# Graph layers on one core: the h and z stores moved within a Sync turn, edge loads split into 96 rows and one, accumulators cleared in pieces

**Profiler page.** How to read it: one execution, slowest core, us unless ns; L and a number is a source line. 1 busy time by engine, 2 the same in 40 slices (tenths; PEclk the granted TensorE clock), 3 DMA queues, 4 the chain that set the end, 5 groups by cost and what they waited for, 6 DMA issues and landing times. The chain is left out here.

```text
span 6684.5 us, 118960 instructions
## 1 busy us (share of the span) xinstructions
PE 4921.5 (74%) x24993; PEld 3856.0 (58%) x24993; DVE 4272.9 (64%) x12481; ACT 3860.7 (58%) x10736; POOL 4579.6 (69%) x4731
## 2 busy tenths in 40 slices
PE   1366666666666666888888888886888888888886
PEld 0255555555555555666666666664666666666664
DVE  4333343333333345888788878874888888888887
ACT  1444444444444435777777777764666666666664
POOL 1477666666666646777777777773777777777774
PEclk9977887778777787999999999997999999999998
DMA  4555555555555544555555555553555555555554
GB/s 144 158 170 162 157 155 158 154 151 153 154 158 156 153 123 115 151 149 149 151 150 149 149 151 150 149 148 87 147 145 144 145 147 147 147 145 146 146 145 113
DMA packets 657343, 980.53 MB, mean 147 GB/s; under 512 B 174523, under 2 KB 505914, under 8 KB 656444
## 3 DMA queue, kind: packets, MB, share of 16 engines
q0 software_dynamic: 225792, 629.71, 35.0%
q1 hardware_dynamic: 431238, 347.99, 16.5%
HBM read 788.14 MB, written 189.07 MB: 146 GB/s over the span
## 5 line engine op out<-in xcount | busy, mean ns | idle before, releaser
L1131 POOL DMA_INDIRECT slots<-z_tab,rec x3136 | 3048.8, 972 | 965.2 <-issue 932.1
L1304 PE MATMUL pair<-slots,onehot 128*128 128x260 f32 (+1 forms) x9408 | 2633.2, 422 | 156.8 <-DMA slots<-h_tab,rec 121.9
L1304 PEld LDWEIGHTS pair<-slots,onehot 128*128 128x128 f32 x9408 | 1842.6, 206 | 515.6 <-issue 247.5
L1164 ACT ACTIVATE onehot<-lanes,rec 128x128 f32<-128x128 f32 x4704 | 1495.1, 389 | 1046.6 <-PE pair L1304 1034.6
L1131 POOL DMA_INDIRECT slots<-h_tab,rec x1568 | 1505.2, 960 | 702.2 <-issue 443.1
L1488 DVE SCALAR_TENSOR_TENSOR acc<-pair,rec,acc 128x260 f32 (+1 forms) x2352 | 1030.6, 478 | 953.8 <-PE pair L1304 888.7
L1595 DVE TENSOR_TENSOR slots<-slots,ps_w 128x1040 f32<-128x1040 f32 x784 | 941.5, 1222 | 84.7 <-PE ps_w L1381 72.2
L1352 PE MATMUL ps_x<-w_self_neigh,er_x 128*64 128x128 f32 x6272 | 840.7, 284 | 87.8 <-ACT w_self_neigh L1176 87.4
L1167 ACT ACTIVATE onehot<-onehot,one_c 128x512 f32<-128x512 f32 x1176 | 848.7, 722 | 38.2
L1352 PEld LDWEIGHTS ps_x<-w_self_neigh,er_x 128*64 128x64 f32 x6272 | 695.2, 141 | 207.3 <-ACT w_self_neigh L1176 165.9
L827 PE MATMUL pair<-ident,er_x 128*128 128x128 f32 x396 | 109.7, 432 | 757.3 <-ACT er_x L786 757.3
(11 more groups left out here) (222 smaller groups left out, 5649.4 us busy)
## 6 DMA issues: line engine op xcount, KB each, us to landing
z_tab<-node_z SPq DMA_DIRECT2D x396, 132.0 KB
node_in<-hin_tab SPq DMA_DIRECT2D x398, 128.0 KB
slots<-z_tab,rec POOLq DMA_INDIRECT x3136
node_lhs<-x_tab SPq DMA_DIRECT2D x200, 128.0 KB
out<-wz SPq DMA_DIRECT2D x199, 128.0 KB
node_in<-x_tab SPq DMA_DIRECT2D x198, 128.0 KB
x_tab<-node_in SPq DMA_DIRECT2D x198, 128.0 KB, 2.3
hin_tab<-er_x SPq DMA_DIRECT2D x198, 128.0 KB
```

The costliest lines, as they stand in the source:

```text
L1131: pool.indirect_dma_start(slots[:, k, t, 0:width], None, table, bass.IndirectOffsetOnAxis(ap=rec[:, c, t:t + 1], axis=0),).then_inc(s["row ...
L1164: nc.scalar.activation(onehot[:, b, t, :], lanes[:, :], ACT.Abs, bias=rec_f[:, c, col:col + 1]).then_inc(s["wz0"], 1)
L1304: last = T.matmul(banks[(QUADS * c + q) % BANKS][:, 0:cols_in], onehot[:, b, t, :], slots[:, k, q * QT + t, 0:cols_in], start=(t == 0), st ...
```

**Old kernel.**

| | before |
|---|---|
| time, median of 3 | 6689.53 us (6681.51 to 6690.01) |
| profiled execution | 6686.42 us, span 6684.5 us |
| TensorE busy | 4921.5 us (74%) |
| VectorE busy | 4272.9 us (64%) |
| ScalarE busy | 3860.7 us (58%) |
| GpSimd busy | 4579.6 us (69%) |
| gathers of the mean stage (GpSimd) | 1568, 960 ns each |
| gathers of the attention stages | 3136, 972 ns each |
| bytes moved | 980.53 MB, mean 147 GB/s |

**Computes.**

```python
h = jnp.maximum(_layernorm(x, axis=-1), 0.0)
# layer 0: mean over incoming edges
neigh_sum = jax.ops.segment_sum(h[src], dst, num_segments=12500)
deg = jax.ops.segment_sum(jnp.ones((200000,)), dst, num_segments=12500)
x = x + (h @ W_self.T + b_self) + (neigh_sum / jnp.maximum(deg, 1.0)[:, None]) @ W_neigh.T
h = jnp.maximum(_layernorm(x, axis=-1), 0.0)
# two attention layers, each
z = (h @ W).reshape(n, 4, 64)
e = leaky_relu(sum(z * al)[src] + sum(z * ar)[dst], 0.2)
ex = jnp.exp(e - segment_max(e, dst)[dst])
h = elu(segment_sum(z[src] * (ex / segment_sum(ex, dst)[dst]), dst) + h + b)
# result
x = x + h
```

**Change tried.** Sync stores h and z of turn n at the end of turn n's own moves instead of at the start of the next. The two loads of 97 rows of edge words become one of 96 rows and one of one row each. The accumulators are cleared by ScalarE (two quarters) and VectorE (two quarters) at halves 10 and 12 of the preparation instead of by one GpSimd memset. The attention turns' `attend` waits for a semaphore of VectorE's own earlier operation and increments a counter.

```diff
+        EVEN = whole // 16 * 16
+        CUT = ACC_TILES // 4 * AW
...
-                pool.wait_ge(s_ev, EDGE_STEPS + 2)
-                pool.wait_ge(s_eT, 2 * CT + 1)
-                pool.wait_ge(s_estore, 48)
-                pool.wait_ge(s_pen, 16 * HEADS)
-                pool.memset(accf, 0.0).then_inc(s_xz, 1)
...
-                    sp.dma_start(d_i[0:whole, 1:CE + 1], dst[0:whole * CE].rearrange("(c e) -> c e", e=CE)).then_inc(s_eload, 16)
+                    sp.dma_start(d_i[0:EVEN, 1:CE + 1], dst[0:EVEN * CE].rearrange("(c e) -> c e", e=CE)).then_inc(s_eload, 16)
+                    sp.dma_start(d_i[EVEN:whole, 1:CE + 1], dst[EVEN * CE:whole * CE]
+                                 .rearrange("(c e) -> c e", e=CE)).then_inc(s_eload, 16)
...
-                    sp.dma_start(s_i[0:whole, :], src[0:whole * CE].rearrange("(c e) -> c e", e=CE)).then_inc(s_eload, 16)
+                    sp.dma_start(s_i[0:EVEN, :], src[0:EVEN * CE].rearrange("(c e) -> c e", e=CE)).then_inc(s_eload, 16)
+                    sp.dma_start(s_i[EVEN:whole, :], src[EVEN * CE:whole * CE]
+                                 .rearrange("(c e) -> c e", e=CE)).then_inc(s_eload, 16)
...
-                sp.wait_ge(s_xz, 1)
+                sp.wait_ge(s_xz, 4)
...
+                def cleared(part):
+                    nc.scalar.activation(accf[:, part * CUT:(part + 1) * CUT], zero_c[:, 0:1].broadcast_to([P, CUT]),
+                                         ACT.Copy).then_inc(s_xz, 1)
+
                 for i in range(HALVES):
                     t0 = i % 2 * HALF
+                    if i in (10, 12):
+                        if i == 10:
+                            act.wait_ge(s_eT, 2 * CT + 1)
+                            act.wait_ge(s_ev, EDGE_STEPS + 2)
+                            act.wait_ge(s_estore, 48)
+                            act.wait_ge(s_pen, 16 * HEADS)
+                        cleared((i - 10) // 2)
...
                 for i in range(8, HALVES):
+                    if i == 10:
...
+                        V.memset(accf[:, 2 * CUT:3 * CUT], 0.0).then_inc(s_xz, 1)
+                    if i == 12:
+                        V.memset(accf[:, 3 * CUT:], 0.0).then_inc(s_xz, 1)
                     half_stats(i)
...
-            def attend(dve, n, tiles):
+            def attend(dve, n, tiles, tail=False):
                 V = nc.vector
+                if not tail:
+                    dve.wait_ge(s["rescaled"], n + 1)
+                    dve.sem_inc(dve_turn, 1)
...
-                        def node_moves(n, first=False, last=False):
-                            if first:
-                                tiles = slot_tiles(sp, 0, 2 * PAIRS)
-                            else:
-                                tiles = slot_tiles(sp, PAIRS * n - PAIRS, (2 if last else 3) * PAIRS)
-                                h_z_store(sp, n - 1, tiles[0:PAIRS])
-                                tiles = tiles[PAIRS:]
+                        def node_moves(n, last=False):
+                            tiles = slot_tiles(sp, PAIRS * n, (1 if last else 2) * PAIRS)
                             x1_store(sp, n, tiles[0:PAIRS])
                             sp.wait_ge(s["node_xout"], 16 * PAIRS * n + 16 * PAIRS)
                             if not last:
                                 x1_load(sp, tiles[PAIRS:])
+                            h_z_store(sp, n, tiles[0:PAIRS])
...
-                            h_z_store(sp, NCH - 1, slot_tiles(sp, PAIRS * (NCH - 1), PAIRS))
```

More of the change, by code:

```diff
@@ L544, in _ @@
                                       sq.rearrange("p (h t) -> p h t", h=HEADS)[:, :, 0])
-                dve.wait_ge(s_eload, 112)
+                dve.wait_ge(s_eload, 144)
                 step = [0]
@@ L667, in _ @@
                 for i in range(8, HALVES):
+                    if i == 10:
+                        dve.wait_ge(s_eT, 2 * CT + 1)
+                        dve.wait_ge(s_ev, EDGE_STEPS + 2)
+                        dve.wait_ge(s_estore, 48)
+                        dve.wait_ge(s_pen, 16 * HEADS)
+                        V.memset(accf[:, 2 * CUT:3 * CUT], 0.0).then_inc(s_xz, 1)
+                    if i == 12:
+                        V.memset(accf[:, 3 * CUT:], 0.0).then_inc(s_xz, 1)
                     half_stats(i)
@@ L1078, in _ @@
                             if not gat and c >= SLOTS:
-                                node_moves(c - SLOTS, first=(c == SLOTS))
+                                node_moves(c - SLOTS)
                             if gat and c >= 2:
@@ L1754, in _ @@
                         for i in range(2):
-                            attend(dve, i, [DONE - 1 + i + m for m in range(PAIRS)])
+                            attend(dve, i, [DONE - 1 + i + m for m in range(PAIRS)], tail=True)
                             elu_out(dve, i)
@@ L1789, in _ @@
                         nc.vector.tensor_copy(left[:, 0:1], left[:, 2:3])
-                        attend(dve, 0, ends_at)
+                        attend(dve, 0, ends_at, tail=True)
                         elu_out(dve, 0)
```

**Predicted.** The prediction took GpSimd's gathers, 20.1 us a turn, to bound the first aggregation stage after the change. Its terms summed as 6689.5 - 225 - 35 - 12 + 8, about 6425 us, range 6360 to 6510.

**After the run.** The kernel now needs 5.2% less time.

The changed kernel takes 6339.85 us (median of 4 runs, 6337.96 to 6341.47) against 6687.83 us (6681.51 to 6690.01) of the kernel before: 348 us less, ratio 0.9481, 95% interval 0.9465 to 0.9497. The forecast was 6425 us with a range down to 6360, so the direction and the main mechanism were right and the size was 85 us too small.

The account below looks back on a forecast made before the run.

Parts of the forecast that it names:

- The main cause: First aggregation stage: the ReLU idles 7.38 us until the previous turn's h rows land; storing them in their own turn removes this.
- The limit that takes over: First aggregation stage: GpSimd's gathers take over at 20.1 us a turn against 23.0; the remaining node chain is 16 us.
- The sum of the mean stage: First aggregation stage: 98 turns gain up to 2.9 us each, 284 us, of which 225 us is taken.
- The discount: Mean stage: 284 us is cut to 225 because the first windows were faster already and some jitter will stay.
- About 35 us arrives at the end: Preparation: edge words come 45 us earlier with 96 rows; weights and h0 stores queue behind, so about 35 us arrives.
- Net gain 10 to 15: Preparation: without GpSimd's clear VectorE's 21.46 us cast should be short; four pieces cost some 6 us each; 12 in the sum.
- The loss of up to 8 us in the attention turns: Attention turns: one wait that is already met and one increment cost up to 8 us.
- The rival: First aggregation stage: Sync's wait for z rows delays record and self loads, adding 157 us, about 6800 us; slower 0.02.

**Why the prediction was right in kind and too small in size.**

The mechanism held. What failed were terms of the sum, each too cautious: the end of the mean stage had no term (30 us), the split edge loads were put at 35 us and gave 54, the clears at 12 and gave 21, and a loss of 8 us in the attention turns did not show. Together with about 13 us that no run explains, the forecast of 6425 us lay 85 us above the 6339.85 measured.

**The main cause was read rightly.** In the mean stage, ScalarE's ReLU waited 6.4 us in a turn on average (281.8 us in 44 turns) for the h rows of the turn before to land, because Sync issued that store only behind the next turn's loads. Storing h in its own turn ended the wait. With nothing but the two h stores moved, the kernel took 6426.64 us against 6688.48, 262 us less, and with h and z stores moved 6425.19 us. That is three quarters of the whole gain of 348 us.

**The limit that takes over was read rightly.** The forecast said that GpSimd's gathers would bound the stage at 20.1 us a turn, from the first window of the stage, where the prefetch still hid the wait. After the change every full window of 200 us holds 159 or 160 gathers, and GpSimd's waits for TensorE fell from 138.4 to 1.8 us per 1000 us.

**The sum of the mean stage was too small: 225 us forecast, 259 measured.** The forecast took 98 turns at 2.9 us, 284 us, less a discount for the turns that were fast already. The gathers' phase shrank by 229 us (from 2203.8 to 1974.9 us, first gather to the end of the last), which the 225 met: the first 18 turns ran at 20.0 to 20.8 us before the change too, and about 80 were left to gain from. The discount was a judgement and came out well. What the forecast left out is the end of the stage: from the last gather to the stage's last memset GpSimd idled 67.0 us before and 36.7 after. After the last gather VectorE still had 22 sums of TensorE to add before and 8 after, where a turn has 8, and the last of them was done 50.4 us and 19.7 us later. When TensorE is the slow side, the slots of prefetch are a backlog that has to be worked off after the last gather; when GpSimd is the slow side, only the last turn is left. A change of the bound pays once more there, 30 us here. With nothing but the two h stores moved, that idle time was 36.3 us, so the gain comes from the store order too.

**"About 35 us arrives at the end" for the edge loads was mis-sized: 54 us arrived.** VectorE started on the edge words 54.7 us earlier (45 forecast), and with this part alone the kernel was 54 us faster. The forecast discounted the shift because the weight loads and the stores of h0, the normalised x, queue behind the edge loads. But the weight loads were slow only in the shadow of the narrow loads: from the first weight load to the first h0 store Sync spent 33.5 us before (51.8 to 85.3) and 14.1 us after (14.5 to 28.6). The whole chain moved with them: with the edge loads alone the preparation took 175.3 us instead of 229.6.

While the loads of 97 rows ran, the DMA engines were busy a sixteenth of the time (share 0.06) and moved 26 GB/s; with 96 rows and one they moved 278 GB/s from 15 to 25 us, where the kernel before moved 26. The Trainium skill, page "DMA: Bandwidth & Descriptors", section "Why a DMA increments its semaphore by 16 and not by 1", says that a transfer is dealt to the largest number of engines up to 16 that divides the size of the slowest dimension larger than 1 on both of its sides, which for 97 rows is one and for 96 is sixteen. The trace agrees: one part in sixteen is what the share of 0.06 shows.

**"Net gain 10 to 15" for the clears was mis-sized: the preparation gained 21.** VectorE's cast of 21.46 us was indeed long only because of GpSimd's memset, which the forecast suspected: it took 0.35 us with the clears alone moved away. The forecast then charged part of the four pieces, some 6 us each (they took 5.5 and 5.6). They were free: with the clears alone moved the preparation became 21.3 us shorter, as much as the cast. The late ones of the 14 halves in which x is normalised are held by the load of x and not by computing: VectorE idled 14.67 us before half 12 in the kernel before, and still 5.34 us with its pieces in place. That x load stood behind an h0 store whose issue took 14.98 us before and 14.99 after, right behind the store of the records.

The Trainium skill, page "SBUF — State Buffer", section "Who interferes with whom", describes a pair of ports that VectorE and GpSimd share: whichever issues first has it for its whole instruction and the other stands still. The page limits this to some of VectorE's operations and names casts among the operations that can take the pair, in a mode that uses both ports; no trace here shows the mode. By that rule the memset, which started 0.5 us before the cast, would hold it to its own end; the trace agrees, since the cast ended 0.2 us after the memset.

**The loss of up to 8 us in the attention turns did not show.** The forecast charged it for one wait that is already met and one counter increment in each. Both attention stages together took 4157.8 us in the kernel before and 4145.1 after. The four kernels in which one part was changed, with the attention code of before, took 4142.6 to 4152.9, so the difference is within what unchanged code varies by (4142.6 to 4157.8 us, with the kernel before). The added wait was not tried alone; no cost of it is visible.

**The rival did not come about.** The forecast named a way to a slower kernel, about 6800 us: Sync now waits for the z rows before it goes on to the next record and self loads, and these could become the bound. It did not become the bound: the mean stage ran at the 20.1 us a turn of GpSimd's gathers. In the turn from 1304 to 1324 us of the kernel after, Sync issued the last z store at 1318.01 us and the next record load at 1320.70, which had to wait for VectorE's last add of the chunk (over at 1320.52) anyway.

Taken together: 34 us too little in the mean stage, 19 for the edge loads, 9 for the clears, 8 for a loss that did not come, and about 13 us by which the attention stages differ, whose cause stays open.

**What to carry to other kernels.**

If an early window of a stage, still living on its prefetch, runs faster than the rest, that window shows the pace to expect once the wait is gone. Count only the turns that were slower than it, and add the backlog that no longer has to be drained at the stage's end. A one-buffer tile is only as free as the place of its store in the issuing engine's program: issue the store as soon as the tile is ready and before the next blocking wait. Before discounting a gain at the head of a queue, ask whether what stands behind was slow by itself or only in the shadow of what stood ahead.

**What was not expected of the hardware.**

A load of 97 rows of 8 KB ran at 26 GB/s with the DMA engines busy 0.06 of the time; with 96 rows and one, 278 GB/s moved in the same ten microseconds of the kernel. The issue of the loads behind it became slow as well: one bias load's issue took 11.15 us before and 0.47 us after.

A VectorE cast of 128x392 elements took 21.46 us beside a GpSimd memset of 21.77 us, and 0.35 us without it. ScalarE's seven activations in the same stretch took 3.54 us, as elsewhere. Of the memset's four pieces, 6500 columns took 5.47 us on VectorE and 5.60 us on ScalarE, so that two engines, with two pieces each, were busy about 11 us each with the 26,000 columns for which GpSimd needed 21.8 us.
